# Moving the first gathers of the combine ahead of the last expert loads, and its additions two experts later

**Profile.** One profiled execution on the slowest core, in us unless ns is written; L12 is line 12 of the kernel. 1 busy time (PEld: TensorE's weight loads), 2 busy tenths in 40 slices (PEclk: granted clock), 3 DMA queues, 4 the chain that ended last, 5 costly groups with the idle time before them and its releaser, 6 DMA issues.

```text
span 1430.9 us, 28719 instructions
## 1 busy us (share of the span) xinstructions
PE 1298.4 (91%) x9260; PEld 1156.8 (81%) x9260; DVE 999.2 (70%) x2071; ACT 799.4 (56%) x1543; POOL 453.8 (32%) x490
## 2 busy tenths in 40 slices
PE   4888850899999999769999999999999999999998
PEld 4566640688888888659999899899899998998997
DVE  5688853377777777657668677677676686776665
ACT  4223212366666666436666576666666666666664
POOL 1066777111110011336216324243262162241110
PEclk9999975899999999889999999999999999999999
DMA  8993232598999899621001001010010010110000
GB/s 325 423 355 116 97 117 95 162 306 296 301 296 305 292 305 303 214 79 45 1 23 46 10 29 31 15 37 15 15 51 0 22 44 4 31 31 1 8 1 9
DMA packets 58383, 173.67 MB, mean 121 GB/s; under 512 B 10064, under 2 KB 26960, under 8 KB 56144
## 3 DMA queue, kind: packets, MB, share of 16 engines
q1 hardware_dynamic: 35952, 103.61, 20.2%
q0 software_dynamic: 21504, 67.13, 15.0%
q10 hardware_dynamic: 864, 2.12, 0.4%
HBM read 86.83 MB, written 85.98 MB: 121 GB/s over the span
## 4 chain that ended last, share of the span: by engine, by line
PE 66%; DMA 9%; issue 8%; POOL 6%; DVE 6%; ACT 3%; SPq 1%; another core or an unknown queue 0%; POOLq 0%; DVEq 0%; ACTq 0%
PE bank L800 17%; PE bank L805 9%; DMA experts<-in_moe_in 7%; PE bank L852 7%; PE bank L789 6%; POOL y_rows L427 5%; PE bank L719 4%; PE bank L835 4%; PE bank L825 4%; PE bank L893 3%; PE bank L826 2%; PE bank L836 2%; PE bank L732 2%; PE bank L707 1%; PE bank L576 1%
## 5 line engine op out<-in xcount | busy, mean ns | idle before, releaser
L800 PE MATMUL bank<-layer_r 128*128 128x256 f32 x2048 | 308.1, 288 | 9.4 <-issue 4.9
L1315 DVE TENSOR_TENSOR layer_r<-W,layer_r 128x1024 fp32r<-128x1024 f32 (+2 forms) x229 | 256.4, 1120 | 48.0 <-ACT layer_r L1135 48.0
L800 PEld LDWEIGHTS bank<-layer_r 128*128 128x128 f32 x2048 | 266.3, 191 | 14.1 <-issue 12.8
L1135 ACT ACTIVATE layer_r<-W 128x1024 fp32r<-128x1024 f32 (+2 forms) x226 | 221.7, 981 | 59.6 <-PE bank L852 37.2
L531 POOL TENSOR_TENSOR layer<-layer 128x256 f32<-128x256 f32 x120 | 87.5, 729 | 422.6 <-ACT layer L1210 422.1
L719 PE MATMUL bank<-experts_r 128*96 128x512 f32 x768 | 195.9, 404 | 3.6 <-DVE experts_r L1499 3.4
L501 POOL DMA_INDIRECT rows<-y_rows,sidx x128 | 170.1, 1329 | 55.2 <-issue 32.3
L805 PE MATMUL bank<-layer_r 128*128 128x256 f32 x1024 | 175.2, 283 | 0.0
L719 PEld LDWEIGHTS bank<-experts_r 128*96 128x96 f32 x768 | 122.2, 164 | 52.4 <-issue 7.6
L427 POOL DMA_INDIRECT y_rows<-W x128 | 129.9, 1015 | 61.4 <-issue 55.6
L805 PEld LDWEIGHTS bank<-layer_r 128*128 128x128 f32 x1024 | 145.6, 192 | 0.0
(11 more groups left out here) (143 smaller groups left out, 2302.7 us busy)
## 6 DMA issues: line engine op xcount, KB each, us to landing
y_rows<-D SPq DMA_DIRECT2D x32, 1024.0 KB, 38.1
experts<-y_rows POOLq DMA_DIRECT2D x64, 512.0 KB, 4.5
y_rows<-experts SPq DMA_DIRECT2D x64, 512.0 KB, 4.3
W<-in_w SPq DMA_DIRECT2D x32, 416.0 KB, 5.0
experts<-in_moe_in SPq DMA_DIRECT2D x64, 192.0 KB, 4.7
experts<-in_moe_down SPq DMA_DIRECT2D x64, 96.0 KB, 4.4
y_rows<-W POOLq DMA_INDIRECT x128, 2.4
rows<-y_rows,sidx POOLq DMA_INDIRECT x128, 3.4
```

What stands on the lines that cost most here:

```text
L800: pe.matmul(out, Whi1[s][:, c * step + at:c * step + at + P], x_[:, c, :], start=(n == 0 and c == 0 and x_ is hi), stop=False, skip_group_ ...
L1135: nc.scalar.activation(Whi1[i % 2][:, 0:W.shape[1]], W, ACT.Copy).then_inc(S["d_whi"], 1)
L1315: return nc.vector.tensor_tensor(dst, src, hi.bitcast(F32), ALU.subtract)
```

**Timings so far.**

- median of 3 runs: 1433.91 us (1432.16 to 1434.63)
- span of the profiled execution: 1430.9 us
- TensorE matmul busy: 1298.4 us (91%)
- VectorE busy: 999.2 us (70%)
- ScalarE busy: 799.4 us (56%)
- GpSimd busy: 453.8 us (32%)
- expert rows loaded by GpSimd: x64, 512.0 KB, 4.5 us to landing
- expert rows stored by SyncE: x64, 512.0 KB, 4.3 us to landing
- gathers: x128, 3.4 us to landing

**Computes.**

```python
x = x + L0_attn(layernorm(x))                      # 16 heads of 16, linear attention with decay
h = layernorm(x)
probs = softmax(h @ gate_w.T); scores, idx = top_k(probs, 8)          # of 64 experts
xbuf[e, pos] = h[token]                                               # 512 places for each expert
g, u = xbuf @ w_gate[e].T, xbuf @ w_up[e].T                           # 256 -> 96
y = (silu(g) * u) @ w_down[e].T                                       # 96 -> 256
x = x + sum over the 8 chosen experts of  score * y[e, pos]
x = x + L1_attn(layernorm(x))                      # 16 heads of 128, gated, RMS norm
x = x + L1_ffn(layernorm(x))                       # 256 -> 1024 -> 256
```

**Modification.** GpSimd's loop of `load_rows` ends with expert 61. The two gathers of choice 0 then stand ahead of the load of expert 62, and those of choice 1 ahead of the load of expert 63, each behind the same waits for stored results as before. `COMBINE_FROM` goes from 59 to 61, so VectorE adds choice 0 in step 61 and choice 1 in step 62, choice 2 in the last step, and choices 3 to 6 after the last result.

```diff
-COMBINE_FROM = E - TOPK + 3
+COMBINE_FROM = E - 3
...
             for e in range(B2):
                 load_rows(e, e)
-            with pool.Fori(1, E // B2) as i:
+            with pool.Fori(1, E // B2 - 1) as i:
                 for s in range(B2):
                     load_rows(i * B2 + s, s)
...
             slots_of(0)
-            for k in range(TOPK):
+
+            def gather_first(k):
                 top_expert = E - TOPK + k
                 pool.wait_ge(b_stored[0], 16 * (top_expert // 2 + 1))
                 pool.wait_ge(b_stored[1], 16 * ((top_expert + 1) // 2))
                 gather_rows(0, k)
+
+            for k in range(B2):
+                gather_first(k)
+                load_rows(E - B2 + k, k)
+            for k in range(B2, TOPK):
+                gather_first(k)
             rsqrt(pool, "d_var3", "d_rstd3", var[:], rstd[:], 1)
```

**Estimate beforehand.** The prediction took TensorE and VectorE passing work in 5.23 us steps, with DMA engines 93% busy, to bound the last experts; 7.6 - 1.2 = 6.4 us faster gave 1427.5 us, range 1424.5 to 1431.0.

**Outcome.** New time over old: 0.9964, so close to no change.

| | before | after |
|---|---|---|
| median | 1434.52 us (6 runs) | 1429.05 us (6 runs) |
| ratio, 95% interval | | 0.9964 (0.9952 to 0.9976) |
| span of the profiled execution | 1430.9 us | 1425.8 us |

By the ratio the change gains 5.2 us (0.36% of 1434.5); the medians differ by 5.5 us. One of the six executions of the kernel after took 2229.3 us, at a granted clock of 0.634 against 0.962 to 0.968 in the other five, and the ratio is taken without it. The forecast was 1427.5 us, 6.4 us less than the 1433.91 us known then. Measured again in 12 runs on another occasion, the same kernel had a ratio of 0.9973 (0.9962 to 0.9984).

What follows compares the result with a forecast made beforehand.

Steps and rivals of the forecast that it cites:

- this stall: Last five experts: VectorE idles 6.78 us before choice 0's addition; removal takes 27.6 us to about 20.0 us, 7.6 us less.
- the charge of 1.2 us for lateness: Loads of experts 62 and 63: issued about 576.2 and 582, landing 581.7 and 587.5; 1.2 us given back.
- a full step as 5.23 us: Experts 59 to 63: three full steps of 5.23 us, about 0.5 us for additions, last step 3.8 us; about 20.0 us.
- The additions behind the last result: After the last result: moved additions fall into the wait for the last store and its gather, costing nothing.
- The gain carried to the end: Hand-over to layer 1: layer 1 starts earlier by the whole gain.
- The rival: Loads of experts 62 and 63 some 4 us late, TensorE stops twice, lower clock: 1437 us; slower by over 0.2%: 0.04.

**Why the prediction was right, and where a term was off.**

- **The main cause.** VectorE works in program order. In the kernel before, the first addition of gathered rows stood at the end of expert step 59, but its gathers were issued behind the load of expert 63, at 580.30 us. VectorE stood idle for 6.78 us in front of it, TensorE then had no input and idled 7.23 us, and the products that followed ran partly at the lower clock level (1.2 GHz): twelve of them took 4.62 us, where they take about 3.0 us. The change took this wait away, and the time from VectorE's product of hidden values of expert 59 to that of expert 63 fell from 27.60 to 21.67 us. The prediction named this stall and its removal, and that held: 5.2 us faster measured, 6.4 us forecast, inside the range.
- **What the 5.93 us are made of.** The wait of 6.78 us is gone, and so is one of 0.51 us behind the slower products. Two of the four pairs of additions left this stretch, about 0.79 us each (a step with a pair took 5.44 us, one without 4.65 us). Against that stands a new wait of 2.88 us. That sums to about 6.0 us.
- **Which half did it.** The prediction credited the early gathers and the later additions together. Runs showed that either is enough. With the additions alone moved the kernel took 1424.65 us (ratio 0.9937), with the gathers alone moved 1428.47 us (0.9964), and with both 1429.05 and in a second measurement 1429.48 us (0.9964 and 0.9973). With the additions two steps later, gathers issued at 580.6 us are still in time for an addition at 591.1 us. So the gathers' new place brought nothing on top, and most likely took back part of the gain: the interval with the additions alone (0.9918 to 0.9956) lies clear of that of the second measurement (0.9962 to 0.9984), and touches that of the first (0.9952 to 0.9976).
- **The step that was mis-sized: the charge of 1.2 us for lateness.** The prediction looked for it at the two loads of rows that the change pushes back. It had the load of expert 62 going out at 576.2 us; it went out at 578.37 us, because the gathers ahead of it first waited for the stored result of expert 56, until 575.93 us. That of expert 63 went out at 582.22 us as forecast, but took 7.0 us to land and not 5.5 us. TensorE waited for them, 0.94 and 0.24 us, but VectorE lost only about 0.2 us by this: it began on expert 62's rows 0.51 us after the start of its operation before, and 0.33 us with the additions alone moved. What cost more was a transfer that the prediction had not looked at. The weights of expert 62, issued at 581.97 us on another queue, took 7.3 us to land while the DMA engines were 99% busy (4.9 us in the kernel before), and VectorE waited 2.88 us for them. With 416 KB of layer 1's weights moved out of that stretch they landed in 5.1 us, this wait vanished, the 21.67 us became 19.66 us, and the kernel took 1425.14 us (0.9942). With the loads put ahead of the gathers TensorE no longer waited for rows, but VectorE still waited 2.60 us for the weights, and the ratio was 0.9962. With the additions alone moved it waited 1.53 us. So in these single executions about half of the 2.88 us is there without the early gathers, once the stall no longer hides the landing of the weights, and the rest came with them.
- **A second term off, the other way.** The prediction took a full step as 5.23 us, a mean that contained waits (one of 1.06 us for the weights just before the product of expert 59). Without the new wait the four steps come to about 4.65 + 4.65 + 5.44 + 3.77 = 18.5 us, an estimate from this trace, where 20.0 us had been expected. Together with the 1.2 us this gave 21.2 us, and 21.67 us were measured. That the two came so close is in part luck: one term was about 1.5 us too long and the other about 2.0 us too short.
- **The additions behind the last result.** They were said to cost nothing. From the product of expert 63 to the last addition it was 14.86 us before, 15.40 and 13.64 us in two executions of the whole change, and 14.58 us with the additions alone. Single executions scatter by more than 1 us here, so whether they cost something below that is not settled.
- **The gain carried to the end.** What follows the last addition took 810.6 to 811.1 us in all seven profiled executions, so layer 1 passed on, within 0.5 us, whatever the stage before it gained.
- **The rival.** The rival to the forecast had both loads about 4 us late, two stops of TensorE and its clock at the lower level, 1437 us in all. The loads did go out 4.9 and 3.7 us late, but TensorE's waits stayed under a microsecond in one execution. In the other it waited 1.92 us for the rows of expert 63, and the twelve products after it took 4.59 us in place of about 3.0 us. So the mechanism exists, but it stayed smaller than the stall that was removed.

In the kernel with the additions alone moved the weights of expert 62, which SyncE issues, landed in 5.8 us, and with GpSimd's gathers and loads in their new order in 7.3 us. That transfers issued by the one engine bear on those of the other fits the Trainium skill, "DMA: Bandwidth & Descriptors", section "Issuing engines are not separate DMA queues": DMAs started by the sync and gpsimd engines end up on the same 16 DMA engines and interleave. Here GpSimd's load of expert 63, issued at 582.22 us, and SyncE's weights of expert 62, issued at 581.97 us, landed together near 589.3 us.

The same page of the Trainium skill, section "Anatomy of one DMA — SWDGE (gpsimd) path", fits one transfer alone as about 2.0 us plus the bytes at 436 GB/s; for 512 KB that is an estimate of 3.2 us. The trace of before has a median of 4.5 us, and the load of expert 63 took 7.0 us in the kernel after, so the measured times decide. The load of expert 63 shared the DMA engines with others while they were 99% busy; that this makes the difference is argued, as no run here times such a load alone.

**What to carry to other kernels.**

When an in-order engine waits for data, first ask whether its use of them can move later before moving the transfer earlier: the later use brought no new wait for gathered rows in the expert steps, while the earlier transfers went into a stretch where the DMA engines had little room. When a transfer is moved into a full stretch, look at every other transfer that is due there, those of other queues too, and ask which has the least slack. A transfer that is wanted only later, like the 416 KB of layer 1's weights here, is the one to push back.

**What was not expected of the hardware.**

- In this stage a transfer's time to landing hung on what was queued beside it: the same 192 KB, the weights of expert 62, landed in 4.9 us in the kernel before, in 5.8 us with the additions alone moved, in 7.3 us with the whole change, and in 5.1 us with the whole change and 416 KB of other weights moved away. The median of such transfers over 400 to 560 us of the kernel before was 4.7 us, while that of the expert results with 512 KB was 4.3 us.
- A high DMA share does not by itself tell how long a wait will be. Over 580 to 590 us it was 0.99 with a wait of 2.88 us for the weights, 0.98 with 1.53 us (additions alone), and 0.89 with 2.60 us (loads ahead of the gathers).
- TensorE's clock did not fall after an idle gap of 1.62 us (loads ahead of the gathers: the next twelve products took 2.99 us), while after a gap of 1.92 us in another (the whole change measured again) they took 4.59 us and the granted clock averaged 0.83 over 590 to 600 us. These are two single executions, and what decides between them is not shown.
